# Values ahead of the share products, and the causal mask inside VectorE's maximum, in a two-layer attention tower

## The diff under test

The value product moves ahead of the share product: X times the value-output matrices of two heads, for half of the tokens, in every step (`values`), after which the share products of all heads add up straight in the output's bank (6 or 7 by batch). The separate token transposes, the split of the share product and `project` are gone. In layer 0 VectorE adds the mask to the scores in PSUM, negates and takes the minimum in one operation, and the exponential reads the negated scores. Some side work moves by a step, and the order of VectorE's work within a step changes.

```diff
-        IDB = sb("ident_bf16", [128, 128], BF16)
-        MKB = sb("mask_bf16", [128, 128], BF16)
...
-        XTB = [ra(1024 * i, 1024) for i in range(2)]
-        OHI = [ra(15360 + 1024 * i, 512) for i in range(2)]
-        OLO = [ra(15872 + 1024 * i, 512) for i in range(2)]
+        UHI = [ra(0, 1024), ra(15360, 1024)]
+        ULO = [ra(1024, 1024), ra(16384, 1024)]
+        CAUSAL = fa(17216, 512)
...
-        HEADS = {0: (30, "b"), 1: (32, "b"), 2: (33, "a"), 3: (34, "c")}
+        HEADS = {0: (28, "a"), 1: (29, "b"), 2: (31, "b"), 3: (33, "b")}
         def start_of(b):
-            return H * (b + 1) + 2
+            return H * (b + 1) + 1
...
 # ScalarE
+            def values(n):
+                p, z = n // 2, value_half(n)
+                act.wait_ge(s["u_mm"], n + 1)
+                if p >= 2:
+                    act.wait_ge(s["av"], 8 * p - 8)
+                A(UHI[p % 2][:, 512 * z:512 * (z + 1)], bank(0), ACT.Copy).then_inc(s["u_hi"], 1)
...
                     A(PB[i][:, k, 0:w], bank(SBANK[k])[:, 0:w], ACT.Exp, bias=NMAX[:, 4 * i + k:4 * i + k + 1],
-                      accum_out=DEN[:, 4 * i + k:4 * i + k + 1]).then_inc(s["exp"], 1)
+                      scale=-1.0 if l == 0 else 1.0, accum_out=DEN[:, 4 * i + k:4 * i + k + 1]).then_inc(s["exp"], 1)
...
                 beside(n, "b")
-                if third:
-                    p = n - 2
-                    act.wait_ge(s["av"], 4 * p + 4)
-                    A(OHI[p % 2], bank(6), ACT.Copy).then_inc(s["o_hi"], 1)
                 if first:
+                    values(n)
                     exps(3)
...
 # VectorE
+            def values(n):
+                p, z = n // 2, value_half(n)
+                half = slice(512 * z, 512 * (z + 1))
+                dve.wait_ge(s["u_hi"], n + 1)
+                V.tensor_tensor(ULO[p % 2][:, half], bank(0), UHI[p % 2][:, half].bitcast(F32), ALU.subtract)\
+                    .then_inc(s["u_lo"], 1)
...
-                    V.tensor_reduce(NMAX[:, 4 * i + k:4 * i + k + 1], bank(SBANK[k])[:, 0:w], AX.X, ALU.max,
-                                    negate=True).then_inc(s["nmax"], 1)
+                    o, least = bank(SBANK[k])[:, 0:w], NMAX[:, 4 * i + k:4 * i + k + 1]
+                    if l == 0:
+                        ins = V.tensor_tensor_reduce(o, o, CAUSAL[:, 512 - w:512], -1.0, 3e38, ALU.add, ALU.min, least)
+                    else:
+                        ins = V.tensor_reduce(least, o, AX.X, ALU.max, negate=True)
+                    ins.then_inc(s["nmax"], 1)
...
-                beside(n, "a")
                 if first:
                     top(2)
+                beside(n, "a")
                 if second:
                     part(n - 1, 2)
                 if first:
                     over(2, 3)
+                    top(3)
                 beside(n, "b")
                 if first:
-                    top(3)
-                if third:
-                    p = n - 2
-                    dve.wait_ge(s["o_hi"], p + 1)
-                    V.tensor_tensor(OLO[p % 2], bank(6), OHI[p % 2].bitcast(F32), ALU.subtract).then_inc(s["o_lo"], 1)
-                if first:
+                    values(n)
                     over(3, 4)
...
 # TensorE
-                if n:
+                if n == 1:
                     pe.wait_ge(s["q_lo"], n)
+                if n > 1:
+                    pe.wait_ge(s["u_lo"], n - 1)
...
                 pe.matmul(o, QHI[i][:, qs], xh, start=True, stop=False)
-                if l == 0:
-                    pe.matmul(o[:, 128 * j:128 * (j + 1)], IDB[:, :], MKB[:, :], start=False, stop=False,
-                              skip_group_check=True)
                 pe.matmul(o, QHI[i][:, qs], xl, start=False, stop=False)
...
-                three(pe, bank(6)[:, at:512], x[:, 128 * j:128 * (j + 1)], x[:, 512 + 128 * j:512 + 128 * (j + 1)],
-                      PTHI[k][:, at:512], PTLO[k][:, at:512], k == 0, k == 3, skip_group_check=True)\
-                    .then_inc(s["av"], 1)
-
-            def project(p):
-                g, bb = p % H, batch(p)
-                pe.wait_ge(s["o_lo"], p + 1)
-                if g == 0 and bb:
-                    pe.wait_ge(s["y_add"], bb)
-                w = MNH[:, g]
-                ins = three(pe, bank(7), w[:, 2, :], w[:, 3, :], OHI[p % 2], OLO[p % 2], g == 0, g == H - 1,
-                            skip_group_check=True)
+                three(pe, y_bank(b)[:, at:512], UHI[p % 2][:, v], ULO[p % 2][:, v], PTHI[k][:, at:512], PTLO[k][:, at:512],
+                      (g, k) == (0, 0), (g, k) == (H - 1, 3), skip_group_check=True).then_inc(s["av"], 1)
+
+            def values(n):
+                p, z, b = n // 2, value_half(n), chunk(n)
+                g = 2 * (p % (H // 2))
+                if n + 1 < NH:
+                    pe.wait_ge(s["q_lo"], n + 2)
+                w_hi, w_lo = MNH[:, g:g + 2, 2, :], MNH[:, g:g + 2, 3, :]
+                for i in range(2):
+                    at = 512 * b + 128 * (2 * z + i)
+                    o = bank(0)[:, 256 * i:256 * (i + 1)].rearrange("p (h c) -> p h c", h=2)
+                    ins = three(pe, o, XHI[:, at:at + 128], XLO[:, at:at + 128], w_hi, w_lo, True, True)
+                ins.then_inc(s["u_mm"], 1)
...
                 if first:
                     scores(n, 3)
+                    values(n)
                 beside(n, "b")
                 if third:
                     mix(n - 2, 3)
                 if second:
                     turn(n - 1, 3)
-                if fourth:
-                    project(n - 3)
```

More of the change, by code:

```diff
@@ L160, in vocabulary_tower @@
         names = """tokens onehot onehot_sq onehot_late onehot_used tab_phase tab_sin vel_gelu vel_e vel_sq vel_std emb_tab emb_mm emb_out
-            bf_ready eps_ready
+            mask_ready eps_ready
             ln_mean ln_xc ln_sq ln_var ln_std ln_rstd ln_bc ln_out
             x_hi0 x_lo0 x_hi1 x_lo1 x_hi3 x_lo3 x_hi4 x_lo4 squares seed newton rstd
-            xtb_hi xtb_lo mn_mm mn_hi mn_lo mn1_hi mn1_lo
-            rden p_pool p_done q_mm q_hi q_lo s_mm nmax exp pt_mm pt_hi pt_lo av o_hi o_lo y_mm y_add
+            mn_mm mn_hi mn_lo mn1_hi mn1_lo
+            rden p_pool p_done q_mm q_hi q_lo s_mm nmax exp pt_mm pt_hi pt_lo av u_mm u_hi u_lo y_add
             side_mm side_read gate_w gate_bc mod w_hi w_lo h1_lo ln_gain off_ln off_out ffn_out
@@ L204, in seen, with value_half, y_bank @@
             return 128 * (c + 1) if l == 0 else 512
+        def value_half(n):
+            return 1 - n % 2 if layer(n) == 0 else n % 2
+        def y_bank(b):
+            return bank(6 + b % 2)
         def first_query(l, j):
@@ L221, in vocabulary_tower @@
                   "turned": (7, "b"), "first": (7, "c")}
-        HEADS = {0: (30, "b"), 1: (32, "b"), 2: (33, "a"), 3: (34, "c")}
+        HEADS = {0: (28, "a"), 1: (29, "b"), 2: (31, "b"), 3: (33, "b")}
         def start_of(b):
-            return H * (b + 1) + 2
-        PLACES = [((H * bb - 3, "a"), ("tokens", bb)) for bb in range(2 * B)]
-        PLACES += [(HEADS[p], ("heads", p)) for p in HEADS]
+            return H * (b + 1) + 1
+        PLACES = [(HEADS[p], ("heads", p)) for p in HEADS]
         for b_ in range(B):
@@ L420, in split_weights @@
                     .then_inc(s["wsplit2" if w else "wsplit1"], 1)
-            pool.wait_ge(s["y_mm"], 2 * B)
+            pool.wait_ge(s["av"], 4 * NH)
             for e in range(NW):
@@ L495, in first_norm @@
                     A(bchunk(XHI, c), bchunk(XN, c), ACT.Copy).then_inc(s["x_hi0"], 1)
-            def tokens(bb):
-                act.wait_ge(s["side_mm"], until("tokens", bb))
-                A(XTB[bb % 2][:, 0:512], bank(5), ACT.Copy).then_inc(s["xtb_hi"], 1)
             def heads(p):
@@ L566, in beside @@
             def beside(n, at):
-                for bb in range(1, 2 * B):
-                    if (n, at) == (H * bb - 3, "a"):
-                        tokens(bb)
                 for p in HEADS:
@@ L613, in step @@
             def step(n):
-                first, second, third = n < NH, 1 <= n <= NH, 2 <= n <= NH + 1
+                first, second = n < NH, 1 <= n <= NH
                 m = n - 1
@@ L658, in _ @@
             A(SM[:, 146:147], EPS, ACT.Exp)
-            tokens(0)
             query(0)
-            for n in range(NH + 2):
+            for n in range(NH + 1):
                 step(n)
@@ L730, in _ @@
             dve.wait_ge(ld["const"], 16)
-            V.tensor_copy(IDB[:, :], ident)
-            V.tensor_copy(MKB[:, :], mask).then_inc(s["bf_ready"], 1)
             def onehot(k):
@@ L820, in gains @@
                         .then_inc(s["ln_gain"], 1)
[L822 to L826, removed]
             def heads(p):
@@ L1034, in over, with last_product @@
                     V.reciprocal(RDEN[:, 4 * i + lo:4 * i + hi], DEN[:, 4 * i + lo:4 * i + hi]).then_inc(s["rden"], 1)
+                def last_product():
+                    w = seen(layer(n), ORDER[layer(n)][3])
```

(63 more changed lines are left out.)

## The computation

```python
h = tok(x)
h = h + attn0(layernorm(h))   # 8 heads of 128, causal
h = h + ffn0(layernorm(h))    # weights modulated per batch
h = h + attn1(layernorm(h))   # 8 heads of 64, no mask
h = h + ffn1(layernorm(h))    # 64 experts, 42 of them used per token
# attn0, for every batch b and head h:
dot = einsum('bhse,bhte->bhst', q * K**-0.25, k * K**-0.25)
dot = where(tril, dot, -inf)
out = einsum('bhst,bhte->bhse', softmax(dot), v)   # then all heads @ Wu.T
```

## Baseline

| | |
|---|---|
| time, median of 3 runs | 1449.93 us (1449.64 to 1452.02) |
| profiled execution | 1452.95 us, span 1451.1 us |
| busy in the span | PE 94%, PEld 76%, DVE 85%, ACT 69%, POOL 43% |
| 650 to 700 us (end of layer 1): PE, DVE busy | 46.05, 41.61 us of 50 |
| 715 to 730 us (router of the last batch): PE busy, PE clock | 8.60 us of 15, 0.60 |
| 760 us on (experts): PE busy | all of the first 160 us |
| four transposes of tokens (L1190), at 303.77 us | 0.60 us |
| VectorE's maxima (L1021), all of the page | x256, 149.2 us, 583 ns mean |

### Profiler output for the unedited kernel

One profiled execution on the slowest core, in us unless ns is written; L12 is line 12 of the kernel. 1 busy time (PEld: TensorE's weight loads), 2 busy tenths in 40 slices (PEclk: granted clock), 3 DMA queues, 4 the chain that ended last, 5 costly groups with the idle time before them and its releaser, 6 DMA issues.

```text
span 1451.1 us, 20133 instructions
## 1 busy us (share of the span) xinstructions
PE 1369.7 (94%) x6566; PEld 1096.4 (76%) x6566; DVE 1236.8 (85%) x1816; ACT 1005.3 (69%) x1603; POOL 629.8 (43%) x684
## 2 busy tenths in 40 slices
PE   5899889898998999999699999999999999999998
PEld 4688767676776877777468888888888888888886
DVE  5677867868888787888579999999999999999998
ACT  5666555565755766766457777777777777777776
POOL 0333334553444534324315554554455455544550
PEclk9899989999999999999789999999999999999999
DMA  5200000000000000000023223332332233223231
GB/s 174 84 1 1 1 0 1 1 8 11 22 1 8 2 1 1 1 1 1 1 92 133 109 108 126 127 108 108 130 123 108 108 134 119 108 109 138 115 137 58
DMA packets 22715, 95.16 MB, mean 66 GB/s; under 512 B 3008, under 2 KB 4544, under 8 KB 14272
## 3 DMA queue, kind: packets, MB, share of 16 engines
q1 hardware_dynamic: 22656, 94.42, 17.8%
HBM read 92.83 MB, written 1.57 MB: 65 GB/s over the span
## 4 chain that ended last, share of the span: by engine, by line
PE 79%; DVE 12%; ACT 5%; issue 2%; POOL 1%; DMA 0%; DVEq 0%; ACTq 0%
PE banks L177 21%; PE banks L178 21%; PE banks L179 21%; PE banks L1390 5%; DVE arena_f L882 3%; PE banks L1372 3%; PE banks L1368 2%; PE banks L1375 2%; DVE small L1021 2%; ACT arena_f L621 2%; DVE arena_f32r L1028 1%; ACT arena_f32r L630 1%; PE banks L1218 1%; PE banks L1225 1%; DVE arena_f32r L1011 1%
## 5 line engine op out<-in xcount | busy, mean ns | idle before, releaser
L1100 DVE TENSOR_TENSOR arena_f<-arena_f 128x1024 f32<-128x1024 f32 x256 | 351.9, 1375 | 29.4 <-DMA arena_f<-comb 13.8
L1096 DVE TENSOR_TENSOR arena_f32r<-arena_f,arena_f32r 128x1024 fp32r<-128x1024 f32 x256 | 345.9, 1351 | 15.2 <-ACT arena_f32r L671 14.2
L177 PE MATMUL banks<-arena_f32r 128*128 128x512 f32 (+3 forms) x848 | 347.8, 410 | 5.3 <-DVE arena_f32r L1068 4.2
L695 ACT ACTIVATE arena_f<-banks,arena_f 128x1024 f32<-128x1024 f32 x252 | 281.8, 1118 | 82.1 <-PE banks L179 82.1
L179 PE MATMUL banks<-arena_f32r 128*128 128x512 f32 (+3 forms) x848 | 328.7, 388 | 0.0
L178 PE MATMUL banks<-arena_f32r 128*128 128x512 f32 (+3 forms) x848 | 328.7, 388 | 0.0
L671 ACT ACTIVATE arena_f32r<-arena_f 128x1024 fp32r<-128x1024 f32 x256 | 272.8, 1066 | 77.6 <-PE banks L179 75.8
L416 POOL TENSOR_TENSOR arena_f32r<-arena_f,constants 128x256 fp32r<-128x256 f32 x128 | 169.3, 1322 | 349.0 <-DMA arena_f<-in_ew 303.3
L401 POOL TENSOR_TENSOR arena_f<-arena_f,small 128x512 f32<-128x512 f32 (+2 forms) x192 | 181.4, 959 | 304.8 <-DVE small L1034 304.8
L621 ACT ACTIVATE arena_f<-banks,small 128x512 f32<-128x512 f32 (+3 forms) x256 | 155.4, 607 | 144.2 <-DVE small L1021 140.2
L177 PE MATMUL banks<-normed_hi,arena_f32r 128*128 128x512 f32 x596 | 244.8, 411 | 6.0 <-ACT arena_f L676 6.0
(11 more groups left out here) (181 smaller groups left out, 1667.9 us busy)
## 6 DMA issues: line engine op xcount, KB each, us to landing
arena_f<-comb SPq DMA_DIRECT2D x63, 1024.0 KB, 4.8
arena_f<-in_ew SPq DMA_DIRECT2D x64, 257.0 KB, 2.7
arena_f<-in_ffn SPq DMA_DIRECT2D x1, 4630.5 KB, 14.1
arena_f<-in_a SPq DMA_DIRECT2D x1, 2048.0 KB, 11.0
arena_f<-in_tok SPq DMA_DIRECT2D x1, 1024.0 KB, 5.1
arena_f<-in_a SPq DMA_DIRECT2D x4, 256.0 KB, 7.6
out<-residual SPq DMA_DIRECT2D x2, 512.0 KB, 2.6
comb<-arena_f SPq DMA_DIRECT2D x1, 512.0 KB, 4.3
```

The lines of the kernel that those rows point to most:

```text
L177: pe.matmul(o, w_hi, x_hi, start=start, stop=False, **kw)
L695: g = A(HG[k % 4], bank(4 + 2 * (k % 2), 2), ACT.Gelu, bias=WRAW[i][:, 512 + k // 2:513 + k // 2])
L1096: V.tensor_tensor(HLO[k % 2], HG[k % 4], HHI[k % 2].bitcast(F32), ALU.subtract).then_inc(s["hl"], 1)
L1100: V.tensor_tensor(HG[k % 4], HG[k % 4], CB[i][:, 1024 * (k % 2):1024 * (k % 2) + 1024], ALU.mult)\
```

## Timing with the edit

Faster: a run takes 1.5% less time than it did.

The changed kernel takes 1430.16 us (median of 4 runs, 1427.02 to 1433.83), the kernel before 1450.97 us in the same comparison; the ratio is 0.9854 (95% interval 0.9831 to 0.9878). The forecast of 1431 us is met. Where the time came from isn't what was forecast.

The account below looks back on a forecast made before the run. The prediction took TensorE to bound both attention layers, though not alone. Its terms, 13 + 4 + 2.5 + 3 - 3 = 19.5 us off, gave 1431 us, range 1414 to 1444.

Parts of the forecast that it names:

- The mask matmuls: Layer 0, TensorE: removing 128 mask matmuls at 0.1 us each gives 13 us, returned almost in full unless VectorE slows.
- the 0.1 us of the forecast: Cost taken for one mask matmul on TensorE in layer 0, from bounds of 0.04 and 0.235 us.
- VectorE's combined operation: Layer 0, mask addition and minimum on VectorE: expected at the plain reduction's 0.7 us for 512 wide, so nothing added.
- two passes of 1.3 us: Strongest way to slower: combined operation at 512 wide runs twice, giving 1462 us; slower by over 0.2% had chance 0.08.
- a term of perhaps 3 us: Copy and subtraction no longer between share products of successive heads, with earlier maxima: frees perhaps 3 us.
- The shorter end: Last head's copy, subtraction and projection ahead of the residual addition go: some 2.5 us off.
- Token transposes gone: Eight sets of token transposes, 0.60 us each, go: some 4 us off.
- value matmuls narrower: Per head, three 512-wide projection matmuls become six 256-wide value matmuls, twice the weight loads: 3 us allowed against.

## Review

### Why the total was right and its terms were not

The main cause of the gain is the order in which VectorE works, and not the mask. The kernel before queued the third and fourth maximum of each head behind pieces of the feed-forward and router work; one piece of the feed-forward's weight modulation ahead of a maximum took 1.71 us, another 2.15 (at 339.33 us). An exponential waits for its maximum, and TensorE's next scores wait for the exponential to free their bank. Moving those two maxima ahead of the side work, with nothing else changed, took the kernel before from 1451.9 to 1441.26 us. Putting them back in the changed kernel took it from 1430.16 to 1444.5 us. So the order is worth 10.6 to 14.3 of some 21 us. TensorE's wait for exponentials in layer 1 went from 15.2 to 4.3 us with the change, and to 16.3 us with the old order put back.

- **The mask matmuls, forecast at 13 us: the step that failed.** The forecast took TensorE as the limit of a layer-0 step (the slot of one head) and expected its saved time back almost in full. With the mask put back on TensorE, the changed kernel took 1431.16 us against 1430.16, and with no mask anywhere 1428.49. A step without side work took 6.99 us before, 6.94 changed, 7.01 with TensorE's mask and 6.86 with none. With the mask on TensorE, TensorE waits for nothing in such a step. Without it, TensorE waits some 0.2 us in each for VectorE's subtraction of low parts ahead of the transposes. The four matmuls are then worth some 0.15 + 0.17 = 0.32 us of TensorE a step, 0.08 us each (an estimate from the step lengths and waits with TensorE's mask and with none), close to the 0.1 us of the forecast; it was the return that was mis-sized. Over the whole of layer 0 this wait was 8.9 us (9 times) before, 16.4 us (10 times) with the whole change except that TensorE kept the mask, 19.8 us (31 times) with no mask, and 21.6 us (31 times) changed. So some 3 to 5 us of saved work turned into a wait for the next engine, and the rest of the rise belongs to other parts of the change. Moving the mask to VectorE gave 2.4 us in the 23 layer-0 steps that ran at a granted clock of 0.99 or more in both traces; in the other eight the trace of the changed kernel is 6.2 us longer, at a clock of 0.84 to 0.85 against 0.92 to 0.96. Whether the change lowered that clock isn't shown.
- **VectorE's combined operation, forecast as free: nearly right.** It takes 697 ns at 512 wide, the plain maximum 685, not two passes of 1.3 us. A second instruction of 142 ns reads the accumulator and was not in the forecast; it lies for the most part over the next operation. Together they cost a step without side work 6.94 - 6.86 = 0.08 us, or 2.6 us in 32 steps (an estimate).
- **The new order, forecast inside a term of perhaps 3 us: mis-sized.** It measured 10.6 us alone and 14.3 us when taken back. The forecast saw the diff move two calls and did not look at what stood in front of them: the trace of before already showed a 2.78 us wait of the scores behind a 1.71 us modulation piece.
- **The shorter end, forecast at 2.5 us: about right.** From the last head's query copy to the last residual addition it went from 30.23 to 27.54 us, 2.7 us less. With the new order alone it was 29.44 us, so some 0.8 us of that is the order, and 1.9 us is left for the rest of the change, the copy, subtraction and projection that are gone among it.
- **Token transposes gone (4 us) and value matmuls narrower (3 us against).** Eight sets of 0.60 us are 4.8 us, so the forecast's own term was a little low. These were not run alone. With the old order put back, what was left of the change was 1451.9 - 1444.5 = 7.4 us. The end was then 1.0 us shorter than before (29.24 us, at a granted clock of 0.88 against 0.94). The mask adds little, as said above, and the moved places as a whole nothing measurable: with all side work back at its old places the changed kernel took 1430.75 us. The rest, some 6 us less what the mask gave, belongs to the values, the transposes and the freed waits together; which of them stays open.

The total came out at 1431 forecast and 1430.16 measured by luck: an overestimate of the mask, by some 9 to 12 us, was made up by an underestimate of the order, by 8 us or more, and of what is left beside them (4 + 2.5 - 3 = 3.5 us forecast, 7.4 us measured with the old order put back, the mask's small gain included).

### What to carry to other kernels

When a diff removes work and also reorders a queue, price the order from the trace: look at what stands ahead of each moved instruction and who waits at the end of its chain. Put the short instruction that another engine waits for ahead of long side work in the queue of one engine. Before crediting work taken from an engine that is busy 93% of a stretch, ask which wait it reaches next; here taking all of a step's mask matmuls out brought it from 7.01 us to 6.86 and no further, as TensorE then waited for VectorE. And compare granted clocks before a difference of a few us between two traces is put down to the edit.

### What the runs showed that was not expected

- VectorE's add-and-minimum with both PSUM input and PSUM output runs at the speed of the plain maximum (697 against 685 ns). The separate read of the accumulator is recorded at 142 ns, but the next operation starts only 0.01 us later than behind a plain maximum at 512 wide (0.62 against 0.61 us) and 0.05 us later at 384 (0.55 against 0.50 us).
- A masking matmul recorded at 235 ns cost far less: all four of a step without side work changed its length by 7.01 - 6.86 = 0.15 us, and uncovered a wait of some 0.17 us.
- The changed kernel with its mask put back on TensorE ran at granted clocks of 0.977 to 0.983 over the whole run, with it on VectorE at 0.973 to 0.977. The two executions at 0.977 took 1431.44 and 1427.02 us, so the nearly equal medians may hide a small gain of moving the mask.
- Moving only layer 1's head-weight preparation back gave 1438.59 us, with runs from 1431.42 to 1442.05, while moving it back together with the feed-forward pieces gave 1430.75 us. The three slower executions had granted clocks of 0.972 to 0.973, the fastest 0.978. So the places may interact, and what one set gave alone did not tell what both give; the cause stays open.
